# Cross-attention by autocorrelation with a routed feed-forward: ninth value by stride, VectorE order, earlier KE and Q on TensorE

**Profiler page.** The page is one execution under the profiler, slowest core; times in us unless marked ns, Lnnn a source line. Parts: engine busy times, 40 slices in busy tenths (PEclk is TensorE's granted clock), DMA queues, the critical chain, the costliest instruction groups (busy, mean ns, idle before and its releaser), DMA issues.

```text
span 1375.1 us, 24172 instructions
## 1 busy us (share of the span) xinstructions
PE 1243.0 (90%) x6464; PEld 1029.9 (75%) x6464; DVE 1095.1 (80%) x3556; ACT 981.1 (71%) x1762; POOL 822.6 (60%) x774
## 2 busy tenths in 40 slices
PE   3459999999999999999999999999999999999998
PEld 2347778778777878877787887778787777878886
DVE  6788887888788778788778878878887887888752
ACT  6777777877776776777777777777777777877630
POOL 2646567567556656655765765666575566667530
PEclk7669999999999999999999999999999999999999
DMA  6221111111111110111111011111101111111000
GB/s 208 92 79 54 62 62 54 48 39 46 62 61 62 38 62 23 61 62 61 62 38 62 23 61 62 61 54 46 52 33 61 62 61 50 51 38 47 32 31 31
DMA packets 29498, 77.53 MB, mean 56 GB/s; under 512 B 4320, under 2 KB 4448, under 8 KB 29408
## 3 DMA queue, kind: packets, MB, share of 16 engines
q1 hardware_dynamic: 29408, 76.69, 16.3%
HBM read 59.90 MB, written 16.78 MB: 56 GB/s over the span
## 4 chain that ended last, share of the span: by engine, by line
DVE 39%; PE 35%; issue 15%; ACT 9%; DVEq 1%; DMA 0%; SPq 0%; POOL 0%; ACTq 0%; POOLq 0%
PE bank L348 10%; PE bank L350 10%; PE bank L349 10%; DVE rest L701 5%; DVE rest L711 4%; DVE w L716 3%; DVE top L696 3%; DVE ninth L708 3%; DVE next L705 3%; DVE t_lo L797 3%; PE bank L467 3%; ACT wo_s L489 2%; ACT qs L489 2%; DVE stats L687 2%; DVE act_in L728 1%
## 5 line engine op out<-in xcount | busy, mean ns | idle before, releaser
L348 PE MATMUL bank<-aw_hi,t_hi 128*128 128x288 f32 (+1 forms) x768 | 252.8, 329 | 1.1 <-DVE t_lo L797 1.1
L350 PE MATMUL bank<-aw_hi,t_lo 128*128 128x288 f32 (+1 forms) x768 | 252.9, 329 | 0.0
L349 PE MATMUL bank<-aw_lo,t_hi 128*128 128x288 f32 (+1 forms) x768 | 252.7, 329 | 0.0
L650 POOL TENSOR_TENSOR qs<-qs,ke_i 128x512 f32<-128x512 f32 x64 | 82.6, 1291 | 283.1 <-ACT ke_i L554 283.1
L348 PE MATMUL bank<-bt_hi,t_hi 128*128 128x512 f32 x512 | 202.8, 396 | 1.2 <-DVE t_lo L797 1.1
L350 PE MATMUL bank<-bt_hi,t_lo 128*128 128x512 f32 x512 | 202.9, 396 | 0.0
L349 PE MATMUL bank<-bt_lo,t_hi 128*128 128x512 f32 x512 | 202.8, 396 | 0.0
L348 PEld LDWEIGHTS bank<-aw_hi,t_hi 128*128 128x128 f32 x768 | 144.9, 189 | 14.0 <-issue 1.3
L349 PEld LDWEIGHTS bank<-aw_lo,t_hi 128*128 128x128 f32 x768 | 144.9, 189 | 12.8
L350 PEld LDWEIGHTS bank<-aw_hi,t_lo 128*128 128x128 f32 x768 | 145.0, 189 | 11.5
L583 ACT ACTIVATE w<-bank,neg_max 128x128 f32<-128x128 f32 x256 | 73.0, 368 | 89.1 <-DVE rest L701 89.1
(11 more groups left out here) (114 smaller groups left out, 3522.2 us busy)
## 6 DMA issues: line engine op xcount, KB each, us to landing
xa<-x SPq DMA_DIRECT2D x32, 512.0 KB, 3.3
c<-ctx SPq DMA_DIRECT2D x64, 256.0 KB, 3.7
res<-x SPq DMA_DIRECT2D x32, 512.0 KB, 4.1
out<-y SPq DMA_DIRECT2D x32, 512.0 KB, 3.0
y<-b_t SPq DMA_DIRECT2D x10, 256.0 KB, 3.1
res<-a_t SPq DMA_DIRECT2D x6, 256.0 KB, 4.0
y<-a_t SPq DMA_DIRECT2D x5, 256.0 KB, 3.5
act_in<-a_t SPq DMA_DIRECT2D x5, 256.0 KB, 4.4
```

Source lines behind the costliest of these rows:

```text
L348: nc.tensor.matmul(dst, st[0], mv_[0], start=start, stop=False)
L349: nc.tensor.matmul(dst, st[0], mv_[1], start=False, stop=False)
L350: return nc.tensor.matmul(dst, st[1], mv_[0], start=False, stop=stop)
L650: tt(qs[:, :], qs[:, :], ke_i[:, s, :], ALU.mult).then_inc(q_terms, 1)
```

**Starting point.**

| what | value |
|---|---|
| median of three runs | 1377.38 us (1376.52 to 1378.04) |
| span of the profiled execution | 1375.1 us |
| TensorE matmul busy | 1243.0 us, 90% |
| VectorE busy | 1095.1 us, 80% |
| ScalarE busy | 981.1 us, 71% |
| GpSimd busy | 822.6 us, 60% |
| chain that ended last | VectorE 39%, TensorE 35%, issue 15%, ScalarE 9% |
| granted TensorE clock | 0.9 of full speed or more in 37 of 40 slices, 0.6 to 0.7 in the first three |

**Task.**

```python
def attention(Q, K, V):                       # per batch row and head, FFT over the 128 positions
    qf, kf = fft(q, axis=2), fft(k, axis=2)
    corr = ifft(qf * conj(kf), axis=2).real
    w, idx = top_k(corr.transpose(0, 1, 3, 2), 9)   # nine delays per channel
    w = softmax(w)
    out = sum(w[..., i] * v[min(idx[..., i] + pos, L - 1)] for i in range(9))

def ffn(x):
    gates = softmax of the 16 largest of x @ Wr.T, scattered into G   # 64 experts
    h = einsum('nd,krd->nkr', x, A)
    return 2 * einsum('nkr,kdr->nd', h * G[:, :, None], B)

x = x + attention(layernorm(x), ctx, ctx)
x = x + ffn(layernorm(x))
```

**Patch.**

- `ninth` is no longer a buffer with a copy of its own: `next8` gets 64 places per 128-wide tile, all set to the marker value at the start, the eight next values are written into the first eight, and `ninth` is a view of `next8` with a stride of eight, whose first element is the ninth value and whose other seven are markers. The VectorE copy and its semaphore step go.
- VectorE's order in a step was zf product, we product, wo product, x2 (residual sum), zf sum. It becomes zf product, x2, we product, zf sum, wo product.
- In steps with feed-forward, `start_unit(u+1)` is issued inside `h_group(0)` after four of its eight chunks (`s = 0`), or inside `y_half(1)` after six of eight (`s = 1`), and not behind them.
- ScalarE's two instructions for `ke_i` move from behind `q_swapped` to right behind those for `ke_r`, ahead of `wt_hi` and `t_hi`.

```diff
--- before.py
+++ after.py
@@ -151,8 +151,8 @@
 
         top8 = sb("top8", [L, NT, 8])
         neg_max = sb("neg_max", [L, NT])
-        next8 = sb("next8", [L, NT, 8])
-        ninth = sb("ninth", [L, NT, 8])
+        next8 = sb("next8", [L, NT, 64])
+        ninth = next8[:, :, ::8]
         w_sum = sb("w_sum", [L, NT])
         w_inv = sb("w_inv", [L, NT])
         stats = sb("stats", [L, 2, 2, 6])
@@ -359,9 +359,11 @@
                                                    act_in[:, (4 * h + c) * L:(4 * h + c + 1) * L], ident)
                     last.then_inc(t_mm, 1)
 
-            def h_group(g, j):
+            def h_group(g, j, unit_after=None):
                 lo, hi = GROUPS[g]
                 for c in range(NC):
+                    if g == 0 and c == 4 and unit_after is not None:
+                        start_unit(unit_after)
                     if g == 2 and c % 4 == 0:
                         pe.wait_ge(t_hi, 4 * j + c // 4 + 1)
                         pe.wait_ge(t_lo, 4 * j + c // 4 + 1)
@@ -369,8 +371,10 @@
                                  (aw[0][:, c, lo:hi], aw[1][:, c, lo:hi]), c == 0, c == NC - 1)
                 last.then_inc(h_mm, 1)
 
-            def y_half(h, j):
+            def y_half(h, j, unit_after=None):
                 for c in range(NC):
+                    if h == 1 and c == 6 and unit_after is not None:
+                        start_unit(unit_after)
                     if h == 0 and c % 4 == 0:
                         pe.wait_ge(t_hi, 4 * j + c // 4 + 3)
                         pe.wait_ge(t_lo, 4 * j + c // 4 + 3)
@@ -473,12 +477,12 @@
                         three(P_KO[:, :], const("odd_fwd_v"), pair(c_op), True, True).then_inc(ko_mm, 1)
                     if ffn and s == 0:
                         pe.wait_ge(x2, 2 * i - 1 if back else 2 * ROWS)
-                        h_group(0, j)
+                        h_group(0, j, u + 1 if att else None)
                     if ffn and s == 1:
                         if isinstance(m, int) and i == 2:
                             pe.wait_ge(lo_staged, len(jobs))
-                        y_half(1, j)
-                    if att and (s == 0 or more):
+                        y_half(1, j, u + 1 if att and more else None)
+                    if att and (s == 0 or more) and not ffn:
                         start_unit(u + 1)
 
             iterations(pe, body)
@@ -529,6 +533,10 @@
                         after(act, e_real, u - 1)
                         copy(ke_r[0:HALF, s, :], P_KE[0:HALF, :])
                         copy(ke_r[HALF:L, s, :], P_KE[0:HALF, :]).then_inc(ke_r_out, 1)
+                        after(act, e_terms, u - 1)
+                        copy(ke_i[0:HALF, s, :], P_KE[HALF:L, :])
+                        nc.scalar.activation(ke_i[HALF:L, s, :], P_KE[HALF:L, :], ACT.Copy, scale=sign[HALF:L, :])\
+                            .then_inc(ke_i_out, 1)
                     if prev:
                         act.wait_ge(wt_mm, v + 1)
                         after(act, wo_mm, v)
@@ -549,10 +557,6 @@
                         after(act, zc, u)
                         swapped(qs, P_Q).then_inc(q_swapped, 1)
 
-                        after(act, e_terms, u - 1)
-                        copy(ke_i[0:HALF, s, :], P_KE[HALF:L, :])
-                        nc.scalar.activation(ke_i[HALF:L, s, :], P_KE[HALF:L, :], ACT.Copy, scale=sign[HALF:L, :])\
-                            .then_inc(ke_i_out, 1)
                     if prev:
                         act.wait_ge(we_mm, v + 1)
                         after(act, ze, v)
@@ -608,7 +612,7 @@
         def _(pool):
             tt = nc.gpsimd.tensor_tensor
             nc.gpsimd.memset(minus_half[:, :], -0.5)
-            nc.gpsimd.memset(ninth[:, :, :], TAKEN).then_inc(zeroed, 1)
+            nc.gpsimd.memset(next8[:, :, :], TAKEN).then_inc(zeroed, 1)
 
             def split_c_lo(u, s):
                 pool.wait_ge(c_hi, u + 1)
@@ -695,30 +699,28 @@
                 for t in range(NT):
                     last = nc.vector.max(top8[:, t, :], corr_[:, t * L:(t + 1) * L])
                 last.then_inc(top_step, 1)
-                dve.wait_ge(top_step, 6 * u + 1)
+                dve.wait_ge(top_step, 5 * u + 1)
                 nc.vector.tensor_scalar(neg_max[:, :], top8[:, :, 0], -1.0, None, ALU.mult)
                 for t in range(NT):
                     last = nc.vector.match_replace(rest[:, t, :], top8[:, t, :], corr_[:, t * L:(t + 1) * L], TAKEN)
                 last.then_inc(marked8, 1)
                 alone(dve, marked8, u + 1)
                 for t in range(NT):
-                    last = nc.vector.max(next8[:, t, :], rest[:, t, :])
+                    last = nc.vector.max(next8[:, t, 0:8], rest[:, t, :])
                 last.then_inc(top_step, 1)
-                dve.wait_ge(top_step, 6 * u + 2)
-                nc.vector.tensor_copy(ninth[:, :, 0], next8[:, :, 0]).then_inc(top_step, 1)
-                alone(dve, top_step, 6 * u + 3)
+                alone(dve, top_step, 5 * u + 2)
                 for t in range(NT):
                     last = nc.vector.match_replace(rest[:, t, :], ninth[:, t, :], rest[:, t, :], TAKEN)
                 last.then_inc(top_step, 1)
-                dve.wait_ge(top_step, 6 * u + 4)
+                dve.wait_ge(top_step, 5 * u + 3)
                 dve.wait_ge(w_exp, u + 1)
                 for t in range(NT):
                     last = stt(w[:, t, :], rest[:, t, :], TAKEN, w[:, t, :], ALU.is_equal, ALU.mult,
                                accum_out=w_sum[:, t:t + 1])
                 last.then_inc(top_step, 1)
-                dve.wait_ge(top_step, 6 * u + 5)
+                dve.wait_ge(top_step, 5 * u + 4)
                 nc.vector.reciprocal(w_inv[:, :], w_sum[:, :]).then_inc(top_step, 1)
-                dve.wait_ge(top_step, 6 * u + 6)
+                dve.wait_ge(top_step, 5 * u + 5)
                 tt(w[:, :, :], w[:, :, :], w_inv[:, :, None].broadcast_to([L, NT, L]), ALU.mult).then_inc(w_ready, 1)
 
             def gate_h(g, j):
@@ -802,24 +804,25 @@
                         dve.wait_ge(ke_r_out, u + 1)
                         dve.wait_ge(q_swapped, u + 1)
                         tt(zf[:, :], P_Q[:, :], ke_r[:, s, :], ALU.mult).then_inc(q_real, 1)
+                    if back:
+
+                        dve.wait_ge(out_mm, z + 1)
+                        dve.wait_ge(res_in[1 - k], 16 * (m + k))
+                        half = res[:, 1 - k, s * CH:(s + 1) * CH]
+                        tt(half, half, P_OUT[s][:, :], ALU.add).then_inc(x2, 1)
                     if prev:
                         after(dve, ze_lo, v)
                         dve.wait_ge(we_swapped, v + 1)
                         tt(we[:, :], P_WE[:, :], ke_r[:, 1 - s, :], ALU.mult).then_inc(e_real, 1)
+                    if att:
+                        dve.wait_ge(q_real, u + 1)
+                        dve.wait_ge(q_terms, u + 1)
+                        tt(zf[:, :], zf[:, :], qs[:, :], ALU.add).then_inc(zc, 1)
+                    if prev:
                         after(dve, zo_lo, v)
                         dve.wait_ge(wo_swapped, v + 1)
                         dve.wait_ge(ko_out, v + 1)
                         tt(wo[:, :], P_WO[:, :], ko_r[:, :], ALU.mult).then_inc(o_real, 1)
-                    if back:
-
-                        dve.wait_ge(out_mm, z + 1)
-                        dve.wait_ge(res_in[1 - k], 16 * (m + k))
-                        half = res[:, 1 - k, s * CH:(s + 1) * CH]
-                        tt(half, half, P_OUT[s][:, :], ALU.add).then_inc(x2, 1)
-                    if att:
-                        dve.wait_ge(q_real, u + 1)
-                        dve.wait_ge(q_terms, u + 1)
-                        tt(zf[:, :], zf[:, :], qs[:, :], ALU.add).then_inc(zc, 1)
                     for n in jobs_of(m, i, s, 0):
                         stage_lo(n)
                     if s == 1 and back:
```

More of the change, by code:

```diff
@@ L804, in body @@
                         tt(zf[:, :], P_Q[:, :], ke_r[:, s, :], ALU.mult).then_inc(q_real, 1)
[L805 to L812, removed]
                     if back:
@@ L818, in body @@
                         tt(half, half, P_OUT[s][:, :], ALU.add).then_inc(x2, 1)
+                    if prev:
+                        after(dve, ze_lo, v)
+                        dve.wait_ge(we_swapped, v + 1)
+                        tt(we[:, :], P_WE[:, :], ke_r[:, 1 - s, :], ALU.mult).then_inc(e_real, 1)
                     if att:
@@ L822, in body @@
                         tt(zf[:, :], zf[:, :], qs[:, :], ALU.add).then_inc(zc, 1)
+                    if prev:
+                        after(dve, zo_lo, v)
+                        dve.wait_ge(wo_swapped, v + 1)
+                        dve.wait_ge(ko_out, v + 1)
+                        tt(wo[:, :], P_WO[:, :], ko_r[:, :], ALU.mult).then_inc(o_real, 1)
                     for n in jobs_of(m, i, s, 0):
```

**Forecast.** TensorE, nearly always busy, was taken to bound the steady stage: 1.67 - 0.8, nearly 0.9 us a row, gives 27 us over 31 rows, plus about 5 us from rows without feed-forward: 1345 us, range 1322 to 1369 us.

**After the run.** The edit cost 0.52% of the run time.

| | before | changed |
|---|---|---|
| median, us | 1376.95 (1376.02 to 1378.04) | 1384.10 (1383.54 to 1384.65) |
| ratio | | 1.0052 (95% interval 1.0038 to 1.0067) |
| span of the profiled execution, us | 1375.1 | 1382.2 |
| VectorE busy, us | 1095.1 | 1055.8 |
| mean time of a row in the steady stage, us | 40.37 | 40.49 |

The changed kernel is 0.5% slower. A row is timed here from one product that finishes `w` to the same one of the next row (26 rows in the middle). The 7.1 us come as 1.5 us in the first four rows, 26 x 0.12 = 3.1 us in the steady ones and 2.5 us in the last two.

A forecast was written before the change was run, and what follows sets the result against it.

The forecast's parts named there:

- the term for `wt_hi` behind `ke_i`: ScalarE, both seams: `wt_hi` starts about 0.25 us earlier, not the full 1.2; 0.2 us a row of wait moves to WO.
- the first and last rows: Rows without feed-forward, where the copy is bare: a gain of about 5 us in all.
- ScalarE's 1.29 us of idle time ahead of `wt_hi`: ScalarE ahead of `wt_hi`: `ke_i` can fill the idle 1.29 us, so its 0.60 and 0.68 us leave the path.
- TensorE bounds the row, and its wait for `w` goes: TensorE, steady stage: without the copy `w` is ready about when TensorE is free, gaining 1.67 us a row.
- The waits for the gating product and the exponentials: TensorE, last `h` group holding KE and Q: 0.4 us a row for the gating product, 0.2 for the exponentials.
- The rival that was named for the other side: `ke_i` delays `wt_hi` 1.28 us in both steps, plus the gating wait: some 0.4 us a row slower, 1390 us; slower 0.08.

**Why the prediction was wrong.**

The main cause of the outcome: two scheduling moves cost more than the two parts on VectorE gained. Without the moves the kernel took 1335.73 us, 41.3 us less than the 1377.05 us of the kernel before; with both it took 1384.10 us. KE and Q inside the last `h` group make TensorE wait for the exponentials and the gating product, 0.7 us a row, and `ke_i` ahead of `wt_hi` in ScalarE's program makes the transposed `w` late, so that TensorE waits 1.21 us a row ahead of WE.

- **The step that failed: the term for `wt_hi` behind `ke_i`.** The prediction said that `wt_hi` would start 0.25 us earlier than before and that 0.2 us a row of wait would move to WO. At the seam from which it was read, behind `s = 1`, `wt_hi` started 9.60 us after the end of the correlation's matmuls before (1023.62 to 1033.22 us) and 10.06 us after it in the changed kernel (1028.88 to 1038.94 us): 0.46 us later. Only at the other seam, behind `s = 0`, did it start 0.24 us earlier (8.71 and 8.47 us in the mean of 21 rows). The gaps ahead of WE and WO rose from 0.72 to 1.93 us a row, most of it ahead of WE (0.26 to 1.21): a term of 1.2 us a row, six times the estimate. Over 31 rows the difference of 1.0 us is about 31 of the 39 us by which the forecast missed; the rest is in the first and last rows, where the prediction counted a gain of 5 us and 4.0 us were lost.

TensorE, VectorE and ScalarE of the kernel before, around that seam:

```profile
1022.57 1.05 PE L467 MATMUL bank<-plain,zf 128*128 128x128 f32 x8
...
1035.30 0.40 PE L348 MATMUL bank<-wt_hi,split 128*128 128x512 f32 x1
```

```profile
1033.86 0.69 DVE L792 TENSOR_TENSOR wt_lo<-bank,wt_hi 128x512 fp32r<-128x512 f32 x1 [0.22 <-ACT wt_hi L489]
```

```profile
1025.92 1.14 ACT L583 ACTIVATE w<-bank,neg_max 128x128 f32<-128x128 f32 x4 [0.51 <-DVE rest L701]
```

- **Why that term was mis-sized.** ScalarE's 1.29 us of idle time ahead of `wt_hi`, into which `ke_i`'s 1.28 us were to go, was ScalarE waiting for the late `w`. In the changed kernel the transposes of `w` start 1.36 us sooner after the correlation (7.58 and not 8.94 us). Before, `wt_lo` was ready 0.75 us ahead of WE (1034.55 and 1035.30 us). With `wt_hi` 0.46 us later this gives a wait of 1.36 - 0.75 + 0.46 = 1.07 us, and the profile names 1.05 us. With `wt_hi` 0.25 us earlier, as forecast, it would have been about 0.36 us (an estimate from the same numbers). Nearly all of the difference is one instruction on VectorE: `neg_max`, four values per partition, took 0.83 us and not 0.17. The exponentials come behind it and began 2.95 us after the correlation and not 2.30, and from there ScalarE goes without a pause through `ke_i` to `wt_hi`.

VectorE's and GpSimd's timelines of the changed kernel at that place:

```profile
1029.91 0.83 DVE L703 TENSOR_SCALAR neg_max<-top 128x4 f32<-128x4 f32 x1
```

```profile
1029.41 1.30 POOL L623 TENSOR_TENSOR q_lo<-xa,q_hi 128x512 fp32r<-128x512 f32 x1
```

`neg_max` ends at 1030.74 us, as GpSimd's `q_lo` ends at 1030.71. The Trainium skill, "SBUF — State Buffer", section "Who interferes with whom", says that VectorE and GpSimd share a pair of SBUF ports that one instruction locks for its whole length, and counts `tensor_scalar` and `copy` among those that can need it. This trace agrees: the two ends lie 0.03 us apart. The copy of before shows the same, 1026.89 to 1028.11 us beside GpSimd's `c_lo`, 1026.79 to 1028.08 us. It is `ke_i` next to `ke_r` that brings `q_lo` there: GpSimd waits for `ke_i`, and in these steps `q_lo` begins 0.54 us after the correlation and not 1.88. With KE and Q behind the group in both kernels, `neg_max` takes 0.17 us there with `ke_i` behind `q_swapped` and 1.15 us with `ke_i` next to `ke_r`.

- **TensorE bounds the row, and its wait for `w` goes: the outcome was right, the reason for the most part not.** Predicted was a gain of 1.67 us a row, because the copy of the ninth value leaves the way to `w`. Counted between starts of matmuls, that gap was 1.93 us a row before and 0.05 after. But with the strided read alone on the kernel before 1.69 us of it stayed, and with VectorE's new order as well 1.23 us. In the steps with `s = 1`, which had 1.33 of the 1.93 us, `w` was finished 8.66 us after the correlation before and 8.60 us after it with these two parts: what the copy gave up, the weighting of `w` took, held by GpSimd for 3.12 us and not 2.00. Only `ke_i` next to `ke_r`, for which the prediction had no term here, let GpSimd finish earlier; the weighting then took 1.20 us and `w` was there after 7.34 us. With this move alone added to the two parts the gap fell from 1.23 to 0.33 us a row. That the term came out near its size was luck.
- **VectorE's new order, to which the prediction gave no term, brought more than the copy.** The strided read alone took the kernel to 1358.36 us, 18.7 us; the order brought another 22.6 us. It lets the gates finish earlier, so the choice of delays starts 0.11 us after the correlation in the steps with `s = 0`; with the strided read alone it had started 1.17 us after it.
- **The waits for the gating product and the exponentials: right in place and size.** Predicted were 0.4 and 0.2 us a row; the gaps in the changed kernel are 0.47 and 0.24 us. With `ke_i` put back behind `q_swapped` they are 0.50 and 0.53 us, and with KE and Q after seven of the eight chunks besides, the second is gone and the time falls by 17.7 us, from 1370.38 to 1352.70 us.
- **The rival that was named for the other side was the right mechanism.** It had `ke_i` delay `wt_hi` by all of its 1.28 us in both steps, and 1390 us. With `ke_i` next to `ke_r` and KE and Q behind the group that is nearly what happened: `wt_hi` came 1.32 us (`s = 0`) and 0.89 us (`s = 1`) later than with `ke_i` behind `q_swapped`, WE waited 2.03 us a row and the kernel took 1396.72 us. In the changed kernel KE is early enough to spare the seam behind `s = 0`, and only the one behind `s = 1` waits, 1.21 us a row. A chance of 0.08 was too low for a mechanism whose three instructions stood next to each other in ScalarE's timeline.
- **The two moves do not add up.** `ke_i` alone cost 61.0 us, early KE and Q alone 34.7 us, and both 48.4 us. In the steps with `s = 0` the early KE lets `ke_i` start before `w` is there. And `ke_i` next to `ke_r` makes GpSimd's terms, and with them VectorE's weights, earlier: in the steps with `s = 1` the time from the correlation to `w` is 7.34 us with both, 8.45 us with early KE and Q alone. The 1.1 us then go into the wait for `wt_hi`.

Still open: whether `ke_i` between `t_hi` and `q_swapped` would keep the earlier GpSimd terms without holding up `wt_hi`. It was not tried. How the losses in the first and last rows come about was not taken apart either.

**What to carry to other kernels.**

Idle time on an engine ahead of a step is room for other work only if what ends it stays as late as it was; here the same change made it earlier, and work that fitted into the 1.29 us came to stand in the way. When a change has several parts, cost each engine's order anew with the others' new times, and time the parts apart: the two on VectorE alone were 3% faster, and the two moves turned that into 0.5% slower. An instruction that was held by another engine does not give its time back when it is taken out, if the next one in its place is held instead. Filling one wait of an in-order engine by putting other work ahead of the end of a group costs where something waits for that end: in the `h` group the gating product did, and in the `y` half the same move neither cost nor gained.

**What was not expected of the hardware.**

VectorE instructions on a few values can take as long as the GpSimd instruction that they run into. The copy of four values per partition took 0.89 us in the mean and 1.23 us in the row shown; `neg_max`, of the same size, took 0.17 us at best and 0.89 us at most in the changed kernel between 700 and 1300 us. Each `neg_max` there that took over 0.6 us ended within 0.03 us of the end of GpSimd's `q_lo`. Moving other work changed which of them was held: the mean of `neg_max` went from 0.30 to 0.50 us, that of the `zf` sum from 0.76 to 1.23 us, and that of the gate weighting from 1.20 to 0.25 us. The weighting of `w` in the steps `s = 1` took 2.00 us before, 3.12 us with the copy gone and VectorE's new order, and 1.20 us in the changed kernel. Reading the eight values for the second replacement at a stride of eight cost next to nothing, 91 ns for a load against 84 ns.
